# Attention over edges: row numbers for the indirect transfers copied by VectorE into two rings

**Profiler page.** One profiled execution on the slowest core, in us unless ns is written; L12 is line 12 of the kernel. 1 busy time (PEld: TensorE's weight loads), 2 busy tenths in 40 slices (PEclk: granted clock), 3 DMA queues, 4 the chain that ended last, 5 costly groups with the idle time before them and its releaser, 6 DMA issues. The chain is left out here.

```text
span 21311.5 us, 461296 instructions
## 1 busy us (share of the span) xinstructions
PE 17619.6 (83%) x120674; PEld 14031.4 (66%) x120674; DVE 16589.5 (78%) x45120; ACT 11695.4 (55%) x37578; POOL 12335.9 (58%) x13048
## 2 busy tenths in 40 slices
PE   2676666666579999999999999559998888999888
PEld 1333322222258888888888888459998668999766
DVE  3777788888768888988889898875555886555688
ACT  1222244444437777777777777437775225777422
POOL 2777666565536667666767676337775005777300
PEclk8888788888889999999999999779999999999999
DMA  2666555555674444444444444432223001222200
GB/s 86 171 171 171 150 111 112 110 112 110 99 240 123 121 122 123 123 122 122 123 123 123 122 123 122 118 88 67 67 67 49 6 6 49 67 67 67 35 6 6
DMA packets 1922871, 2132.01 MB, mean 100 GB/s; under 512 B 745584, under 2 KB 1597712, under 8 KB 1922544
## 3 DMA queue, kind: packets, MB, share of 16 engines
q0 software_dynamic: 567456, 1314.26, 23.1%
q1 hardware_dynamic: 1355344, 816.91, 15.8%
HBM read 1518.49 MB, written 611.44 MB: 100 GB/s over the span
## 5 line engine op out<-in xcount | busy, mean ns | idle before, releaser
L1610 POOL DMA_INDIRECT e_rows<-x,e_take x3456 | 3335.1, 965 | 1144.0 <-issue 1060.8
L1644 ACT ACTIVATE e_hot<-e_hot,e_here 128x128 f32<-128x128 f32 x10368 | 3123.6, 387 | 1389.6 <-DVE e_hot L1667 1371.8
L629 PE MATMUL e_sums<-e_feat,e_same 128*128 128x480 f32 x3456 | 1967.0, 725 | 1316.5 <-DVE e_feat L697 1316.5
L1630 PE MATMUL e_sums<-e_rows,e_hot 128*128 128x128 f32 x20736 | 2881.2, 275 | 0.0
L613 POOL DMA_INDIRECT e_rows<-table,e_take x1728 | 1930.2, 1117 | 1316.8 <-issue 1280.4
L1630 PEld LDWEIGHTS e_sums<-e_rows,e_hot 128*128 128x128 f32 x20736 | 2681.3, 192 | 0.0
L629 PEld LDWEIGHTS e_sums<-e_feat,e_same 128*128 128x128 f32 x3456 | 803.0, 244 | 2480.5 <-issue 2382.7
L1200 ACT ACTIVATE e_m<-e_th,e_yt 128x64 f32<-128x64 f32 x6480 | 2300.9, 426 | 0.0
L648 ACT ACTIVATE e_feat<-e_feat,e_pay 128x64 f32<-128x64 f32 x5184 | 1284.7, 334 | 1748.2 <-DVE e_feat L672 1712.0
L1062 POOL DMA_INDIRECT e_srow<-src_table,e_at x1620 | 1613.2, 996 | 926.1 <-issue 918.0
L1073 POOL DMA_INDIRECT comb<-e_crow,e_at x1620 | 1662.6, 1026 | 813.0 <-issue 528.7
(11 more groups left out here) (329 smaller groups left out, 46169.3 us busy)
## 6 DMA issues: line engine op xcount, KB each, us to landing
e_pay<-pay_rows SPq DMA_DIRECT2D x432, 470.0 KB, 3.8
order_keys<-key_row SPq DMA_DIRECT2D x810, 128.0 KB
e_keys<-key_row SPq DMA_DIRECT2D x810, 128.0 KB, 3.4
comb<-n_comb SPq DMA_DIRECT2D x600, 164.0 KB
e_rows<-x,e_take POOLq DMA_INDIRECT x3456
order_feat<-in_attr_T SPq DMA_DIRECT2D x810, 64.0 KB
e_basis<-in_attr_T SPq DMA_DIRECT2D x1620, 32.0 KB
e_comps<-in_attr_T SPq DMA_DIRECT2D x1620, 32.0 KB
```

The lines of the kernel that those rows point to most:

```text
L629: ins = pe.matmul(sums[b][q // G][:, 0:AGG0], same[b][:, q, :], feat[b][:, q, 0:AGG0], start=q % G == 0, stop=q % G == G - 1)
L1610: pool.indirect_dma_start(out=rows[t.j][:, q, 0:D], out_offset=None, in_=x, in_offset=bass.IndirectOffsetOnAxis(ap=take[t.j][:, q:q + 1], ...
L1630: ins = pe.matmul(bass.AP(o.tensor, o.offset, [o.ap[0], [DOT - CS * c, 2], [1, CS]]), one[:, q, 2 + c, :], bass.AP(r.tensor, r.offset, [r. ...
L1644: ins = act.activation(one[:, q, 2 + c, :], one[:, q, 0, :], ACT.Copy, scale=here[t.j][:, q, TOWARDS + c:TOWARDS + c + 1])
```

**Timings so far.**

| | before |
|---|---|
| median of 3 runs | 21395.91 us |
| lowest to highest | 21369.98 to 21427.99 us |
| span of the profiled execution | 21311.5 us |
| VectorE busy, whole span | 16589.5 us (78%) |
| GpSimd busy, whole span | 12335.9 us (58%) |
| TensorE matmul busy, whole span | 17619.6 us (83%) |
| ScalarE busy, whole span | 11695.4 us (55%) |
| attention stage (L1081, first to last start) | 6251.3 to 13579.3 us |

**Task.**

```python
n = source-side and destination-side node features (layer norm, then linear)
msg   = ns[src] + nd[dst]                                    # two gathers
w1    = rbf @ W_rbf
m1    = cg_tensor_product(msg, rsh, w1)
a     = leaky_relu(m1_s @ W_alpha) . alpha_dot               # 4 heads
ex    = exp(a - segment_max(a, dst)[dst])
alpha = ex / segment_sum(ex, dst)[dst]
val   = gated(m1 @ W_val)
h     = cg_tensor_product(val, rsh, w2) @ W_vlin
out   = node + segment_sum(alpha * h, dst) @ W_out           # scattered by dst
```

**Patch.** GpSimd no longer copies row numbers. VectorE copies the four columns for the gathers into `take` at the start of its step, and the two columns for the scatter into `place` just ahead of the sum that completes the rows. The wait for the older scatter moves from the copy to the gathers of `crow`. GpSimd's loop peels two turns instead of one.

```diff
--- before.py
+++ after.py
@@ -989,7 +989,8 @@
         WvT, w2, adot = ph.sb("WvT", [64, P]), ph.sb("w2", [P, 2]), ph.sb("adot", [P, 4, 17])
         straight, spare = ph.sb("straight", [P, CS]), ph.sb("spare", [P, 4, 16])
         ident16 = ph.sb("ident16", [P, P], BF16)
-        keys, yt, at = ring("keys", SLOTS, [P, 2, P]), ring("yt", SLOTS, [P, 2, 10]), ring("at", SLOTS, [P, 6], I32)
+        keys, yt = ring("keys", SLOTS, [P, 2, P]), ring("yt", SLOTS, [P, 2, 10])
+        take, place = ring("take", SLOTS, [P, 4], I32), ring("place", SLOTS, [P, 2], I32)
         basis, comps = ring("basis", SLOTS, [P, P]), ring("comps", SLOTS, [P, P])
         srow, crow = ring("srow", 3, [P, 2, D]), ring("crow", SLOTS, [P, 2, COMB + 4])
 
@@ -1009,10 +1010,10 @@
         wl, made, wready, blank, straightened = (ph.sem(n) for n in ("weights", "made", "wready", "blank", "straightened"))
         keys_in, mixed_in, yt_in = ph.sems_of("keys_in", SLOTS), ph.sems_of("mixed_in", SLOTS), ph.sems_of("yt_in", SLOTS)
         srow_in, crow_in, written = g.pool_dmas["e1"]
-        (at_set, mixed_set, w_ps, w_read, mv_set, dup_set, cross_set, dots_set, feats1, m1_lo, m1_hi, m1T_lo, m1T_hi, a_ps,
+        (take_set, mixed_set, w_ps, w_read, mv_set, dup_set, cross_set, dots_set, feats1, m1_lo, m1_hi, m1T_lo, m1T_hi, a_ps,
          ra_set, th_set, lw_set, lg_set, vv_set, by_set, feats2, sv2_hi, sv2_lo, m2_lo, m2_hi, m2T_lo, m2T_hi, h_ps, masks, same_set,
          x_lo, x_hi, mx_lo, mx_hi, mn_set, dif_set, ex_set, kept, scaled, hw_set, g_ps, row_set) = (ph.sem(n) for n in (
-             "at_set", "mixed_set", "w_ps", "w_read", "mv_set", "dup_set", "cross_set", "dots_set", "feats1", "m1_lo", "m1_hi", "m1T_lo",
+             "take_set", "mixed_set", "w_ps", "w_read", "mv_set", "dup_set", "cross_set", "dots_set", "feats1", "m1_lo", "m1_hi", "m1T_lo",
              "m1T_hi", "a_ps", "ra_set", "th_set", "lw_set", "lg_set", "vv_set", "by_set", "feats2", "sv2_hi", "sv2_lo", "m2_lo", "m2_hi",
              "m2T_lo", "m2T_hi", "h_ps", "masks", "same_set", "x_lo", "x_hi", "mx_lo", "mx_hi", "mn_set", "dif_set", "ex_set", "kept",
              "scaled", "hw_set", "g_ps", "row_set"))
@@ -1020,9 +1021,10 @@
         def landed(n, times, more=0):
             return n.value(16 * times, 16 * times * (n.off + 1 + more))
 
-        def steps(eng, step, lag, held=()):
-            run_steps(eng, step, lag, SLOTS, GROUPS, COUNTS + list(held))
-
+        def steps(eng, step, lag, held=(), peel=1):
+            run_steps(eng, step, lag, SLOTS, GROUPS, COUNTS + list(held), peel)
+
+        lists = g.lists[:, :].rearrange("p (k t) -> p k t", k=3)
         with nc.Block() as block:
             @block.sync
             def _(sp):
@@ -1055,32 +1057,27 @@
                     n = s.back(1)
                     if n.exists():
                         pool.wait_ge(wl, 16 * 9)
-                        pool.wait_ge(at_set, n.count(1))
+                        pool.wait_ge(take_set, n.count(1))
                         if n.reuses(3):
                             pool.wait_ge(mv_set, n.count(-2))
                         for q in two:
                             pool.indirect_dma_start(out=srow[n.j % 3][:, q, :], out_offset=None, in_=src_table,
-                                                    in_offset=bass.IndirectOffsetOnAxis(ap=at[n.j][:, q:q + 1], axis=0)).then_inc(srow_in[n.j], 16)
+                                                    in_offset=bass.IndirectOffsetOnAxis(ap=take[n.j][:, q:q + 1], axis=0)).then_inc(srow_in[n.j], 16)
+                        pool.wait_ge(wl, 16 * 9)
+                        if n.reuses(SLOTS):
+                            pool.wait_ge(written[n.j], landed(n, 2, -1))
                         for q in two:
                             pool.indirect_dma_start(out=crow[n.j][:, q, 0:COMB], out_offset=None, in_=combs[2 * n.j + q][0:NP, :],
-                                                    in_offset=bass.IndirectOffsetOnAxis(ap=at[n.j][:, 2 + q:3 + q], axis=0)).then_inc(crow_in[n.j], 16)
+                                                    in_offset=bass.IndirectOffsetOnAxis(ap=take[n.j][:, 2 + q:3 + q], axis=0)).then_inc(crow_in[n.j], 16)
                     w = s.back(5)
                     if w.exists():
                         pool.wait_ge(wl, 16 * 9)
                         pool.wait_ge(kept, w.count(1))
                         pool.wait_ge(row_set, w.count(1))
                         for q in two:
-                            pool.indirect_dma_start(out=combs[2 * w.j + q], out_offset=bass.IndirectOffsetOnAxis(ap=at[w.j][:, 4 + q:5 + q], axis=0),
+                            pool.indirect_dma_start(out=combs[2 * w.j + q], out_offset=bass.IndirectOffsetOnAxis(ap=place[w.j][:, q:q + 1], axis=0),
                                                     in_=crow[w.j][:, q, 0:COMB], in_offset=None).then_inc(written[w.j], 16)
-                    if s.exists():
-                        pool.wait_ge(wl, 16 * 9)
-                        if s.reuses(SLOTS):
-                            pool.wait_ge(srow_in[s.j], landed(s, 2, -1))
-                            pool.wait_ge(crow_in[s.j], landed(s, 2, -1))
-                            pool.wait_ge(written[s.j], landed(s, 2, -1))
-                        pool.tensor_copy(at[s.j][:, :].rearrange("p (k t) -> p k t", k=3),
-                                         g.lists[:, :].rearrange("p (k t) -> p k t", k=3)[:, :, bass.ds(s.t() * 2, 2)]).then_inc(at_set, 1)
-                steps(pool, step, 5, each(2))
+                steps(pool, step, 5, each(2), peel=2)
                 for k in range(SLOTS):
                     pool.wait_ge(written[k], 32 * (GROUPS // SLOTS))
 
@@ -1300,6 +1297,8 @@
 
                     q, a, b, c, r = (s.back(k) for k in (1, 2, 3, 4, 5))
                     ka, kb, kc = a.j % 2, b.j % 2, c.j % 2
+                    if s.exists():
+                        dve.tensor_copy(take[s.j][:, :].rearrange("p (k t) -> p k t", k=2), lists[:, 0:2, bass.ds(s.t() * 2, 2)]).then_inc(take_set, 1)
                     if a.exists():
                         dve.wait_ge(srow_in[a.j], landed(a, 2))
                         dve.wait_ge(crow_in[a.j], landed(a, 2))
@@ -1358,6 +1357,7 @@
                     if r.exists():
                         dve.wait_ge(g_ps, r.count(1))
                         dve.wait_ge(scaled, r.count(1))
+                        dve.tensor_copy(place[r.j][:, :].unsqueeze(1), lists[:, 2:3, bass.ds(r.t() * 2, 2)])
                         row = crow[r.j][:, :, D + 4:COMB]
                         dve.tensor_tensor(row, row, ps_g[:, 0:8 * HD].rearrange("p (t m) -> p t m", t=2), ALU.add).then_inc(row_set, 1)
                     if q.exists():
```

**Outcome.** Change in run time: -0.39%.

| | before | changed | ratio, 95% interval |
|---|---|---|---|
| median of 10 runs | 21403.10 us | 21318.08 us | 0.9961 (0.9950 to 0.9972) |
| lowest to highest | 21340.85 to 21443.24 us | 21235.76 to 21354.67 us | |
| span of the profiled execution | 21311.5 us | 21353.0 us | |
| attention stage, first to last sum of a step (from the start times in the traces) | 7328 us, 9.06 a step | 7262 us, 8.98 a step | |

The change brings 0.39%, 85 us, where 284 us were forecast; 21318 us lies above the range of 20980 to 21300 us. The profiled execution of the kernel before was shorter than any of its ten runs, that of the changed kernel was the longest of its ten, and in it the stage began 92 us later, ahead of anything that the change touches. So the stage is compared and not the span: it became 66 us shorter.

The account below looks back on a forecast made before the run. VectorE was to bound the attention step at 8.31 + 0.33 = 8.64 us, plus 0.06 us of waits: 8.70 us. Over 810 steps at 0.35 us that saves 284 us from 21396, rounded to 21120 us, range 20980 to 21300.

Parts of the forecast that it names:

- a step would be about 8.31 us: Attention stage, VectorE: its 9.05 us step without the 0.73 us idle ahead of L1306, read as waiting for gathered rows.
- 8.64 us: VectorE's forecast bound for an attention step: 8.31 us plus 0.33 us for the two copies.
- GpSimd's chain: Attention stage: six indirect transfers, copy and gaps, 8.63 us a step without waits; the change takes 0.74, leaving about 7.9.
- the loop through both engines: Attention stage: sums, two scatters, copy, four gathers, landing, L1306, sums two steps later; 0.74 us a step taken out.
- The price of the copies: VectorE, attention stage: two added copies at 0.167 us each, 0.33 us a step at most, perhaps less if pipelined.
- The other side: Rival at L1306: waits for landings and sums stay, VectorE pays 267 us more, 21663 us; chance of slower 0.07.

**Why the prediction was right in direction and wrong in size.**

The change was forecast to save 284 us and saved 85. The main cause: taking the copy of row numbers off GpSimd was worth 201 us, not the 551 us that the forecast implies (284 us of gain and 267 us for VectorE's copies), and the rest of the change, above all the two copies on VectorE, took over half of it back. With GpSimd's copy put back into the changed kernel the ratio to the kernel before went from 0.9961 to 1.0055. That step, 0.94% or 201 us, is the relief, uncertain by some 52 us; by the length of the stage in the two traces it is 152 us. What is left, 0.55% or 118 us more than the kernel before, is the price of all else in the change while GpSimd still copies.

**The step that failed: without VectorE's idle time ahead of its first sum "a step would be about 8.31 us".** The stage runs 810 steps of 9.05 us, and VectorE's first operation of a step is the sum that needs the gathered rows. The forecast took all of the 0.73 us a step that VectorE idled ahead of its first sum as a wait for gathered rows and let 0.06 us of it remain. In the changed kernel 0.46 us remain, in two parts.

- 0.235 us is no wait at all but VectorE's loop head: once in six steps it spends 1.40 us on renewing 22 registers. The trace before showed it too, as a gap of 1.36 us put down to "issue", but in the sum of the group it stood together with waits for transfers: 43.5 us of "issue" in 32 steps beside 280.7 us of waits, although the stretch read (442 steps, 4000 us) has some 74 turns: where a transfer was late too, the head was counted as the transfer's. With VectorE's loop written out the changed kernel fell by another 272 us, and the kernel before by 163 us.
- 0.22 us is still a wait for transfers. With one gather left out, which took 1.00 us off GpSimd's part of the loop, this wait went to zero and the time fell by 208 us, to 8.72 us a step and no lower.

So VectorE's own step with the copies is 8.72 us by measurement, where the forecast had 8.64 us. That bound was nearly right, by luck, since two errors cancel: the loop head of 0.235 us was left out, and VectorE's copies were taken at 0.33 us where they add 0.14 (8.31 + 0.235 + 0.14 = 8.69 us). The kernel did not reach the bound, as 0.06 us was allowed for waits and 0.22 us of waiting for transfers is left.

**GpSimd's chain.** GpSimd's part of the loop, from the first scatter to the end of the last gather's issue, fell by 0.69 us (forecast 0.74). But the forecast treated this chain, 8.63 us by its count, as a length of a step that falls one for one and then stops to matter. What held the step was the loop through both engines, which the forecast named but did not add up: sum of the rows, hand-over of 0.84 us, scatters and gathers, landing of 2.2 us, first sum, 6.3 us of VectorE's work. It spans two steps, so 0.69 us in it is at most 0.35 us a step, 280 us. GpSimd's freed time shows as waits of its scatters for VectorE's sum of the rows, from 113.2 to 407.1 us in the stretch read.

**The price of the copies.** Forecast 0.33 us a step, 267 us. They add 0.14 us of busy time, 113 us, since the next operation starts 0.07 to 0.11 us after their start although they are shown as 0.166 us long. With GpSimd's copy in place they and the rest of the change cost 118 us. In the changed kernel, leaving them out (with row numbers fixed) saved 214 us, uncertain by some 56, at a ratio of 0.9861; so in that place the forecast's 267 us are not excluded, though they would not be VectorE's time alone: the wait for rows fell by 0.11 us a step and the mean scatter issue from 1.096 to 1.044 us. I expected that the longer issues come from the copy that stands just ahead of the first sum. That is refuted: with this copy moved behind the sum of the rows the long issues of 1.50 us stayed, yet 105 us were gained. Where these come from is not settled.

**The other side.** The strongest opposite way, waits that stay while VectorE pays for the copies, happened in part: 0.46 of 0.73 us of idle time stayed, 0.22 us of it a wait for transfers. The forecast gave it little since the gap that was removed from GpSimd's chain stands in the loop; it does, but a loop of two steps gives back half of it a step at most.

**The moved wait** (for the older scatter, from the copy to the gathers) was not tried alone. With GpSimd's copy put back but this wait left in its new place the kernel was 118 us slower than the kernel before, so nothing points to a large gain from it; its own size is not shown.

**What to carry to other kernels.**

Idle time ahead of the first operation of a loop body is a sum of the loop head and of waits; look at single gaps at the place of the turn before counting the group as a wait, and if one engine is nearly full, ask what its loop head costs. Where two engines hand work to each other, write the loop out with hand-over and landing and divide by the number of steps it spans: a saving in it is worth that fraction, up to the next limit. A small copy moved to a nearly full engine can cost more than its busy time: here 113 us of busy time stood beside 118 to 214 us in the two comparisons. Where it stands in the step matters too, by 105 us here.

**What the runs showed of the hardware.**

- A loop head that renews 22 registers holds VectorE for 1.36 to 1.40 us, seven register instructions of 45 to 236 ns. The Trainium skill, page "Advanced Engine Details and Errata", section "Control Flow Timing", has a compare-and-branch at about 108 ns; no run here times the branch alone, but it would be a small part of the 1.40 us.
- VectorE's 810 steps of some 25 operations written out as straight code, without loop head, showed no cost of their own: the step was 8.63 us, the shortest of all runs.
- GpSimd starts a scatter no sooner than 0.84 us after the end of the VectorE sum that it waits for: the least of some 740 steps is 0.84 us in each of the eight traces.
- An indirect transfer's issue takes 0.95 to 1.00 us in most places, and longer above all where a scatter starts 0.03 to 0.15 us behind the start of VectorE's first sum of a step: 1.22 us on average in the kernel before and in the one without copies (1.31 at most), 1.50 us in the changed kernel and in the one with its copy for the gathers moved. That it is not only a matter of how the span is recorded shows in the start of the next one, 1.81 us later against 1.29. But the sums are the same in all four kernels, so they do not account for 1.50 us against 1.22: the 1.50 us came only in kernels in which VectorE copies row numbers in every step, and the copy for the gathers need not stand beside the issue for it. No run took the sums away or moved the copy for the scatters, so the cause is argued for the 1.22 us and open for the rest.
